# Square and cube of q on VectorE ahead of th_lo, GpSimd released by th_hi, FFN work at other stages

### What is the reference?

```python
def _derivative(q, p, drive, coupling, bias):
    i_couple = jnp.tanh(q) @ coupling.T
    dq = q - q ** 3 / 3.0 - p + drive + i_couple + bias
    dp = EPSILON * (q + ALPHA - BETA * p)
    return (dq, dp)
...
# per step: dq1..dq4, dp1..dp4 as in RK4 with DT = 0.01, then
q_next = jnp.clip(q + DT / 6.0 * (dq1 + 2 * dq2 + 2 * dq3 + dq4), -20, 20)
p_next = jnp.clip(p + DT / 6.0 * (dp1 + 2 * dp2 + 2 * dp3 + dp4), -20, 20)
...
# FFN on the trace of q (H = 256, 8 experts of 176, shared 704)
probs = softmax(x @ W_router.T); rw, sel = top_k(probs, 2)
combine = zeros((T, E)).at[arange(T)[:, None], sel].add(rw)
sh = (silu_and_mul(x @ Ws_gate_up) @ Ws_down) * sigmoid(x @ W_sgate.T)
eo = silu_and_mul(x @ We_gate_up) @ We_down, per expert
out = x_in + sh + sum_e eo_e * combine_e
```

### What does the change do?

In the stages with k = 1, 2 and 3 DVE forms the square of q itself (ACT does so only for k = 0) and then cubic, both before th_lo; square and cubic are written to PSUM. In these stages the FFN work and the splits of x and w (slot and prepare) stand behind force instead of before the wait for q; in stages with k = 0 they stay before th_lo. The two one-hot products of the routing move from DVE to POOL, POOL waits for th_hi of its stage instead of force and the coupling matmuls, and the tables of stages are new. The separate slots mid and late go; q_lo is formed one stage later, and the last split of x of a block comes in the block itself.

```diff
@@ -83,20 +84,20 @@
-UP_AT = [(3, 3), (4, 4), (6, 6), (7, 7), (9, 10), (11, 11), (12, 12), (13, 13), (15, 15), (16, 16), (18, 19),
-         (20, 20), (22, 22), (23, 24), (26, 26), (27, 28), (29, 29)]
+UP_AT = [(2, 2), (3, 3), (4, 4), (6, 6), (8, 8), (9, 10), (11, 11), (12, 12), (13, 13), (15, 15), (16, 16), (17, 18),
+         (20, 20), (22, 22), (23, 24), (26, 26), (27, 28)]
 SILU_AT = [u[1] + 1 for u in UP_AT]
-HIDE_AT = [5, 8, 11, 12, 13, 14, 15, 18, 19, 20, 21, 22, 25, 26, 29, 30, 31]
+HIDE_AT = [4, 7, 8, 10, 11, 12, 13, 14, 15, 18, 19, 21, 22, 25, 26, 29, 30]
 TURN_AT = 13
 SPREAD_AT = [14, 17, 21, 25, 30]
 COPY_AT = [SPREAD_AT[j // GROUP] + 1 + (j % GROUP) // 2 for j in range(TILES)]
-WEIGH_AT = [16, 17, 18, 20, 21, 22, 24, 25, 26, 28, 29, 30, 34, 37, 38, 40, 41]
-POOL_AT = {0, 1, 3, 10, 11, 12, *WEIGH_AT}
-DOWN_AT = [17, 18, 19, 21, 23, 24, 25, 27, 28, 30, 31, 33, 37, 40, 41, 42, 46]
+WEIGH_AT = [17, 18, 19, 21, 22, 23, 25, 26, 27, 29, 30, 31, 32, 37, 38, 39, 42]
+POOL_AT = {1, 2, 3, 9, 11, 12, *WEIGH_AT}
+DOWN_AT = [18, 19, 21, 23, 24, 25, 27, 28, 29, 30, 31, 33, 37, 39, 41, 42, 46]
 FINISH_AT = [STAGES + 16, STAGES + 17]
 assert len(UP_AT) == len(HIDE_AT) == len(DOWN_AT) == len(WEIGH_AT) == TILES and len(SPREAD_AT) == GROUPS
 assert all(h > s for h, s in zip(HIDE_AT, SILU_AT))
-assert all(w >= max(s, c) and d > w for w, s, c, d in zip(WEIGH_AT, HIDE_AT, COPY_AT, DOWN_AT))
+assert all(w > max(s, c) and d > w for w, s, c, d in zip(WEIGH_AT, HIDE_AT, COPY_AT, DOWN_AT))
 assert DOWN_AT[-1] < FINISH_AT[0] and FINISH_AT[-1] <= STAGES + DOWN_AT[0]
...
@@ -121,12 +122,11 @@
 SPLIT_FIRST = [2, 5]
-SPLIT_NEXT = [17, 18, 19, 20]
-SPLIT_AT = [23, 24, 27, 28]
-ROUTE_OPS = 8
-ROUTE_AT = {2: (1,), 3: (2,), 6: (3,), 7: (4,), 9: (6,), 10: (7,)}
-ROUTE_MID = {1: (0,)}
-ROUTE_LATE = {7: (5,)}
+SPLIT_NEXT = [17, 19, 20]
+SPLIT_AT = [20, 24, 28]
+SPLIT_LAST = 9
+ROUTE_OPS = 6
+ROUTE_AT = {1: (0,), 2: (1,), 3: (2,), 5: (3,), 6: (4,), 8: (5,)}
 def program(nc, x, cond, coupling, bias, w_up, w_down, w_route, identity, spread, iota, e_base, out):
...
@@ -217,7 +216,8 @@
         down_ps = pb("down_ps")
         th_ps = pb("th_ps")
         square_ps = pb("square_ps")
-        th, square = [ps[:, 0:CB].rearrange("p (m b) -> p m b", m=KC) for ps in (th_ps, square_ps)]
+        th, square_first, square, cubic = [ps[:, c:c + CB].rearrange("p (m b) -> p m b", m=KC) for ps, c in (
+            (th_ps, 0), (square_ps, 0), (square_ps, 2 * CB), (square_ps, 4 * CB))]
         comb_tp = route_ps[0:96, 64:128].bitcast(BF16)
         in_cf = sem("in_cf")
...
@@ -393,10 +394,7 @@
                     if t:
                         act.wait_ge(q_clipped, t)
-                    q = q0_of(st // 4)
-                else:
-                    q = q[:]
-                nc.scalar.activation(square, q, ACT.Square, scale=SQUARE[st % 4]).then_inc(squared, 1)
+                    nc.scalar.activation(square_first, q0_of(st // 4), ACT.Square, scale=SQUARE).then_inc(squared, 1)
             def ffn(f, st):
                 if st == 0:
...
@@ -693,6 +691,8 @@
                 at = SPLIT_AT if b else SPLIT_NEXT
                 if b + 1 < BLOCKS and st in at:
                     split_x(b + 1, at.index(st))
+                if b and st == SPLIT_LAST:
+                    split_x(b, 3)
                 for i, at in enumerate(LO_AT):
                     if at == n:
                         w, w_hi, w_lo = [x[:, KC * (i % 2):KC * (i % 2 + 1)] for x in w_tile(i // 2)]
...
@@ -721,46 +721,57 @@
                     if i == 1 and b:
                         dve.wait_ge(q_split, (KC + 1) * b)
                     nc.vector.tensor_scalar(q, q_raw[:], CLAMP, -CLAMP, ALU.min, ALU.max).then_inc(q_clipped, 1)
-                prepare(n)
-                slot()
+                if k == 0:
+                    if st == 0:
+
+                        if t:
+                            dve.wait_ge(q_clipped, t)
+                        add(p_sum[:], p_now[:], P_NEXT, q)
+                    prepare(n)
+                    slot()
+                elif k == 1:
+                    add(y3[:], p_now[:], P_IN_Y3, q0_of(i))
+                elif k == 2:
+                    add(rest3[:], q_in[1][:], R3_Q2, y3[:])
+                else:
+
+                    dve.wait_ge(y4_ready, t + 1)
+                    add(rest4[:], q_in[2][:], R4_Q3 / R4_Q1, y42[:])
                 if k:
                     dve.wait_ge(q_ready, n)
-                if k == 1:
-                    add(y3[:], p_now[:], P_IN_Y3, q0_of(i))
+                    nc.vector.scalar_tensor_tensor(square, q, THIRD[k], q, ALU.mult, ALU.mult).then_inc(squared, 1)
                     add_to_p()
-                elif k == 2:
-                    add_to_p()
-                    add(rest3[:], q_in[1][:], R3_Q2, y3[:])
-                elif k == 3:
-                    add_to_p()
-                    add(rest4[:], q_in[2][:], R4_Q3 / R4_Q1, y42[:])
-
-                mid()
-
+
+                    dve.wait_ge(squared, n + 1)
+                    nc.vector.scalar_tensor_tensor(cubic, square, LINEAR[k], q, ALU.subtract, ALU.mult
+                                                   ).then_inc(cubed, 1)
                 dve.wait_ge(tanh_ready, n + 1)
                 nc.vector.tensor_tensor(th_lo[:], th, th_hi[:], ALU.subtract).then_inc(lo_ready, 1)
-
-                dve.wait_ge(squared, n + 1)
-                nc.vector.scalar_tensor_tensor(cubic[:], square, LINEAR[k], q, ALU.subtract, ALU.mult
-                                               ).then_inc(cubed, 1)
                 if k == 0:
-                    add(p_sum[:], p_now[:], P_NEXT, q)
+
+                    dve.wait_ge(squared, n + 1)
+                    nc.vector.scalar_tensor_tensor(cubic, square_first, LINEAR[k], q, ALU.subtract, ALU.mult
+                                                   ).then_inc(cubed, 1)
+                    if st:
+                        add(p_sum[:], p_now[:], P_NEXT, q)
+
+                dve.wait_ge(cubed, n + 1)
+                rest, factor = ((p_now, -Q_NEXT[0]), (v1, R2_Q1), (rest3, 1.0), (rest4, R4_Q1))[k]
+                nc.vector.scalar_tensor_tensor(force[:], rest[:], factor, cubic, ALU.mult, ALU.subtract
+                                               ).then_inc(summands, 1)
+                if k:
+                    slot()
+                    prepare(n)
+                if k == 0:
+                    add(v1[:], p_now[:], P_IN_V1, q)
                 elif k == 1:
                     add(y4[:], p_now[:], P_IN_Y4, q0_of(i))
                 elif k == 2:
-                    add(y42[:], q_in[1][:], R4_Q2 / R4_Q1, y4[:])
+                    add(y42[:], q_in[1][:], R4_Q2 / R4_Q1, y4[:]).then_inc(y4_ready, 1)
                 else:
                     dve.wait_ge(p_summed, t * 3 + 3)
                     nc.vector.tensor_scalar(p_now[:], p_sum[:], P_HIGH, P_LOW, ALU.min, ALU.max)
-
-                dve.wait_ge(cubed, n + 1)
-                rest, factor = ((p_now, -Q_NEXT[0]), (v1, R2_Q1), (rest3, 1.0), (rest4, R4_Q1))[k]
-                nc.vector.scalar_tensor_tensor(force[:], rest[:], factor, cubic[:], ALU.mult, ALU.subtract
-                                               ).then_inc(summands, 1)
-                late()
-                if k == 0:
-                    add(v1[:], p_now[:], P_IN_V1, q)
                 dve.wait_ge(summands, 2 * (n + 1))
                 nc.vector.scalar_tensor_tensor(
...
@@ -787,17 +798,8 @@
                 elif r == 4:
                     nc.vector.reciprocal(share[:], total[:])
                     op = nc.vector.max_index(which[:], best[:], expo[:])
-                elif r == 5:
+                else:
                     op = nc.vector.tensor_copy(which_f[:], which[:, 0:2])
-                else:
-
-                    rank, one_hot = r - 6, (first, second)[r - 6]
-                    if rank == 0:
-                        dve.wait_ge(prob_ready, f + 1)
-                        if f == 0:
-                            dve.wait_ge(in_const, 4 * 16)
-                    op = nc.vector.tensor_scalar(one_hot[:], iota_s[:], which_f[:, rank:rank + 1],
-                                                 prob[:, rank:rank + 1], ALU.is_equal, ALU.mult)
                 op.then_inc(routed, 1)
             def finish_chunk(f, m):
...
@@ -874,23 +860,28 @@
                     if f == 0:
                         pool.wait_ge(in_const, 4 * 16)
                     nc.gpsimd.tensor_tensor(expo[:], e_s[:], shifted[:], ALU.pow).then_inc(exp_ready, 1)
-                if st == 10:
+                if st == 9:
                     pool.wait_ge(routed, (f + 1) * ROUTE_OPS)
+                    pool.wait_ge(prob_ready, f + 1)
                     pool.wait_ge(gate_ready, f + 1)
+                    for rank, one_hot in enumerate((first, second)):
+                        nc.gpsimd.tensor_scalar(one_hot[:], iota_s[:], which_f[:, rank:rank + 1],
```

(29 more changed lines are left out.)

### What does the profiler show before the change?

One profiled execution on the slowest core, in us unless ns is written; L12 is line 12 of the kernel. 1 busy time (PEld: TensorE's weight loads), 2 busy tenths in 40 slices (PEclk: granted clock), 3 DMA queues, 4 the chain that ended last, 5 costly groups with the idle time before them and its releaser, 6 DMA issues.

```text
span 673.8 us, 33901 instructions
## 1 busy us (share of the span) xinstructions
PE 640.3 (95%) x12832; PEld 608.7 (90%) x12832; DVE 616.9 (92%) x4190; ACT 402.1 (60%) x2244; POOL 181.5 (27%) x404
## 2 busy tenths in 40 slices
PE   3688999999999999999999999999999999999998
PEld 2578899999999999999999999999999999999997
DVE  6799999999999999989999899999999999999961
ACT  2866565656566565656656565665656665665653
POOL 0001123232322323232232323223232322323243
PEclk9975899999999999989999899999999999999999
DMA  8800000000000000000000000000000000000000
GB/s 302 259 2 2 3 3 3 12 3 12 2 12 4 3 12 3 11 3 12 3 3 11 2 12 3 12 3 3 12 2 12 3 12 4 3 11 3 12 2 17
DMA packets 8627, 13.65 MB, mean 20 GB/s; under 512 B 1520, under 2 KB 7984, under 8 KB 8208
## 3 DMA queue, kind: packets, MB, share of 16 engines
q1 hardware_dynamic: 8464, 11.50, 5.0%
HBM read 9.40 MB, written 2.10 MB: 17 GB/s over the span
## 4 chain that ended last, share of the span: by engine, by line
DVE 67%; PE 21%; issue 7%; ACT 3%; DMA 0%; POOL 0%; DVEq 0%; SPq 0%; POOLq 0%
DVE th_lo L741 10%; DVE hidden L822 9%; DVE force L759 8%; DVE cubic L744 7%; PE up_ps L563 6%; DVE p_sum L713 6%; PE down_ps L578 6%; DVE q L766 5%; DVE y L713 5%; DVE rest L713 3%; DVE q_raw L766 3%; PE coup_ps L511 3%; PE coup_ps L505 3%; DVE x_rest L662 2%; DVE w L701 2%
## 5 line engine op out<-in xcount | busy, mean ns | idle before, releaser
L563 PE MATMUL up_ps<-q_hi,w 128*128 128x128 f16 x2176 | 240.2, 221 | 0.2 <-POOL q_lo L869 0.2
L901 POOL TENSOR_TENSOR hidden<-hidden,comb_s 128x128 f32<-128x128 f32 x272 | 123.2, 455 | 330.0 <-DVE force L759 257.6
L389 ACT ACTIVATE th_hi<-q 128x32 f16<-128x32 f32 x384 | 88.0, 229 | 196.3 <-DVE q L766 194.2
L563 PE MATMUL up_ps<-q_lo,w 128*128 128x128 f16 x1088 | 203.2, 222 | 0.0
L505 PE MATMUL coup_ps<-th_hi,c 128*128 128x16 f16 x4096 | 181.5, 171 | 1.9 <-ACT th_hi L389 1.8
L578 PE MATMUL down_ps<-hidden,wd 128*128 128x128 f32 x1088 | 180.3, 289 | 0.0
L563 PEld LDWEIGHTS up_ps<-q_hi,w 128*128 128x128 f16 x2176 | 178.5, 99 | 0.4 <-POOL q_lo L869 0.4
L505 PEld LDWEIGHTS coup_ps<-th_hi,c 128*128 128x128 f16 x4096 | 139.7, 97 | 6.7 <-ACT th_hi L389 2.6
L578 PEld LDWEIGHTS down_ps<-hidden,wd 128*128 128x128 f32 x1088 | 142.0, 191 | 0.0
L511 PE MATMUL coup_ps<-th_lo,c 128*128 128x16 f16 x2048 | 131.0, 172 | 7.3 <-DVE th_lo L741 4.6
L511 PEld LDWEIGHTS coup_ps<-th_lo,c 128*128 128x128 f16 x2048 | 86.3, 97 | 25.6 <-DVE th_lo L741 11.5
(11 more groups left out here) (95 smaller groups left out, 1094.1 us busy)
## 6 DMA issues: line engine op xcount, KB each, us to landing
wf<-in_w_up SPq DMA_DIRECT2D x1, 4224.0 KB, 12.9
wd<-in_w_down SPq DMA_DIRECT2D x1, 2048.0 KB, 22.7
out<-out_s SPq DMA_DIRECT2D x16, 128.0 KB, 2.2
xs<-in_x SPq DMA_DIRECT2D x1, 1920.0 KB, 19.1
sel<-in_spread SPq DMA_DIRECT2D x1, 408.0 KB, 18.8
cf<-in_coupling SPq DMA_DIRECT2D x1, 256.0 KB, 2.5
xs<-in_x SPq DMA_DIRECT2D x1, 128.0 KB, 2.5
ident<-in_identity SPq DMA_DIRECT2D x1, 64.0 KB, 2.4
```

The costliest lines, as they stand in the source:

```text
L563: last = nc.tensor.matmul(up_ps[(f * TILES + j) % UPS][:, h * TOK:(h + 1) * TOK], w16[:, part, k, h, j * P:(j + 1) * P], q[:, k, :], start ...
L901: nc.gpsimd.tensor_tensor(hidden[:, j, :], hidden[:, j, :], comb_s[:, j, :], ALU.mult).then_inc(weighed, 1)
```

### How long did it take before?

| | |
|---|---|
| median of 3 runs | 676.11 us (675.38 to 677.73) |
| the profiled execution's own time | 675.66 us |
| its span in the trace | 673.8 us |
| mean granted TensorE clock | 0.972 |
| PE busy | 640.3 us (95%), 12832 matmuls |
| DVE busy | 616.9 us (92%), 4190 instructions |
| ACT busy | 402.1 us (60%), 2244 instructions |
| POOL busy | 181.5 us (27%), 404 instructions |
| chain that ended last | DVE 67%, PE 21%, issue 7%, ACT 3% |

### What was predicted before the run?

The bound was the serial loop from one q to the next, 512 times, 1.20 us each. Reordering's 0.38 us less shifted's 0.12, times 16 blocks, saves 4 us: 672.5 us, range 665 to 683.

### Did it help?

Run time went down by 1.7%.

The kernel after takes 664.37 us (median of 4 runs, 663.9 to 666.19) beside 675.75 us for the kernel before on the same chip. The ratio is 0.9834, 95% interval 0.9803 to 0.9864: 11.4 us faster. The profiled execution's span is 662.6 us (673.8 before), its mean granted clock 0.979.

The account below looks back on a forecast made before the run.

Parts of the forecast that it names:

- The forecast's own sum: Whole scan: 0.38 us a block won by the reordering, less 0.12 for shifted, over 16 blocks, 4 us, so 672.5 us.
- The reordering wins 0.02 us a stage in 19 stages: Stages with k above 0: square and cubic ahead of th_lo let 19 of 24 gain 0.02 us, 0.38 us a block.
- TensorE became the limit: End of a stage: force ends only about 0.03 us behind the th_lo matmuls, so the reordering wins no more before TensorE limits.
- Five stages stay at 1.20: Five stages a block with an up half and a down tile on TensorE gain nothing and stay at 1.20 us.
- The hidden product behind force stays free, and th_lo is not delayed: DVE's stage order: th_lo still starts at 0.62 to 0.64 us, the 0.19 us hidden product fits before q at 1.17.
- The x_rest operation (a split of x, two a block) costs 0.11 us in either place: The x_rest split cost 0.11 us where it stood and should cost the same behind the clip of a k = 0 stage.
- The routing's subtraction, shifted, now behind force, pushes q by 0.12 us: Stage 3: the subtraction into shifted, standing behind force, delays q by an estimated 0.12 us a block.
- Nothing is charged for POOL beside th_lo and force: POOL's earlier start makes it meet th_lo and force; the forecast charged no time for that.
- The rival named: PSUM lengthens square and cubic, th_lo starts 0.03 us late in 24 stages: with shifted about 682 us; chance of slower 0.28.

### Why the forecast had the direction right and the size wrong

The main cause is the new order on VectorE: square and cubic of q ahead of th_lo, FFN work behind force. It takes force off the end of the stage. Before, force ended 0.03 us behind the th_lo matmuls and released q; after, it ends 0.20 us ahead of them, and most stages with k above 0 take 1.18 us instead of 1.205. With the old order put back in the kernel after, force ended last again, stages without a POOL product took 1.205 us, and the time was 674.25 us instead of 664.37. Some of these 9.9 us are stages of 1.23 us that the new gate of POOL causes in the old order.

The order needs the other parts beside it. The order without POOL's new gate (th_hi of its stage), the new tables and the one-hots on POOL took 716.96 us; with the gate but still the old tables and the one-hots on VectorE it took 678.12. In the kernel after, square and cubic in SBUF cost 18 us and POOL's old gate 39.7 us, of which about 9 are TensorE's waits for POOL's q_lo. The parts' values don't add up, since the value of each depends on the others. The new tables and the one-hots on POOL were not parted, and the tables were not run in the old order with the old gate.

Point by point, against a forecast of 672.5 us, range 665 to 683, chance of faster 0.52; measured were 664.37 us, faster and just below the range. The forecast's own sum, (0.38 - 0.12) x 16 = 4.2 us off 676.1, gives 671.9 and not 672.5.

- The reordering wins 0.02 us a stage in 19 stages: right in place and nearly in size. Seventeen lost 0.02 to 0.03 us each (stage 3 0.04), and so did the two that held an x_rest, beside the share of x_rest. An undisturbed block went from 38.82 to 38.20 us; less 0.20 for x_rest that is 0.42 us a block, where 0.38 were forecast. TensorE became the limit as said: in a stretch of 40 us it is busy 40.00.
- Five stages stay at 1.20: right in number, 1.21 us. They are stages 10, 11, 19, 25 and 29, each behind a stage with an up half and a down tile (9, 10, 18, 24 and 28); the load is felt one stage later than it was booked.
- The hidden product behind force stays free, and th_lo is not delayed: right. th_lo starts 0.63 us behind q in both traces.
- The x_rest operation (a split of x, two a block) costs 0.11 us in either place: wrong, and the failed step of the sum. Its 0.48 us was not its own length but POOL's product of the stage before running under it. In the kernel before, with only POOL's gate moved, x_rest took 282 ns and its stages 1.21 us instead of 1.31. After, it takes 285 ns and costs nothing: 2 x 0.10 us in each of 14 blocks, 2.8 us.
- The routing's subtraction, shifted, now behind force, pushes q by 0.12 us: wrong, the second failed step. It took 357 ns under POOL and takes 224 clear of it, and its stage, 3, went from 1.22 to 1.18 us. That is the 2 us taken off the sum.
- Not in the sum: the trace before has two stretches of 3.4 us at half the granted clock (1.2 GHz) in the scan's later blocks, each in a block 1.0 us longer; the trace after has none there. That is 1.9 us in the two profiled executions. The times say the same: the executions of the kernel before at a mean clock of 0.982 took 673.1 us, those of the kernel after at 0.982 took 663.9 and 664.2, so about 9.1 of the 11.4 us stand without the clock. What ended the stretches is open: stage 2 has up work after and had none before, but the kernel after with POOL's old gate, which has the new tables, had two such stretches again.
- Nothing is charged for POOL beside th_lo and force: right in the sum, by luck, as the forecast gave no reason. It holds because cubic lies in PSUM. The rival named, PSUM making square and cubic longer and th_lo late, had the lengthening right, 199 ns against 191, but th_lo was not late, and SBUF instead loses 18 us.

In the two traces blocks 2 to 15 together took 9.6 us less: 5.9 for the order (14 x 0.42), 2.6 for x_rest (13 of the 14 blocks lie here), 1.9 for the clock, less 0.8 for single stages that were longer, 0.09 to 0.31 us in seven blocks after and 0.04 to 0.17 us in three before; what lengthened these is open. Blocks 0 and 1 took 1.5 us less. That is 11.1 of the 11.2 us by which the spans differ; the medians differ by 11.4.

The rule behind the contention, as the runs show it: while POOL's 128x128 product runs, a DVE operation that started behind it and reads two SBUF operands (x_rest is one), and also the tensor_scalar operations (shifted, the one-hots, the clamp of p, which took 226 ns beside it and 174 clear of it), does not finish until the product has ended, while th_lo (th in PSUM), cubic, force and the hidden product with one input in PSUM keep their 0.19, 0.20 and 0.28 us. With cubic in SBUF force took 0.35 us and ended 0.06 us behind POOL; with POOL started behind q the first add took 0.38 us and ended 0.04 us behind POOL. The Trainium skill, "SBUF — State Buffer", section "Who interferes with whom", says: "A DVE instruction with two SBUF inputs contends with a GpSimd instruction that reads SBUF". These traces agree. The same page, section "SBUF: two separate sides", has the one that starts first keep the shared pair for its whole instruction. Where POOL's product started first the traces agree, for POOL's power operation they don't (last section). For VectorE as the first they don't show it: cubic with both inputs in SBUF started 0.07 us ahead of the product, which still took its 0.45 us.

### What carries over to other kernels?

When VectorE and GpSimd share a loop, lay out by time and by memory which VectorE operations run while GpSimd does. Beside the 128x128 products here those with an input in PSUM passed, and those with two SBUF inputs ended when the product did. A price read off a row is the price beside its neighbours, so look at what else ran in that window before carrying it to another place. Changes like these are worth testing in pairs: the order alone lost 6%, the gate alone 0.7%, and together with the new tables they won 1.7%.

### What did the runs show of the hardware?

- Where square and cubic of q lie decided 18 us of 664, though the two operations that write them are 8 ns longer in PSUM (199 against 191).
- GpSimd's product kept its length in all eight traces, a median of 0.454 to 0.457 us, whatever VectorE did beside it.
- Not every GpSimd operation holds VectorE up. In the kernel before, POOL's power on 128x8 runs for 1.67 us, and an add of two SBUF inputs in the middle of it keeps its 0.18 us:

```profile
339.18 1.67 POOL L876 TENSOR_TENSOR expo<-e_s,shifted 128x8 f32<-128x8 f32 x1 [0.77 <-PE coup_ps L511]
...
339.99 0.18 DVE L713 SCALAR_TENSOR_TENSOR p_sum<-p_now,q_trace 128x32 f32<-128x32 f32 x1
```
